# Layer norms, context product and FFN input of a sandwich layer, moved from a tail of four blocks of 512 tokens into the expert blocks and the scan loop, by groups of 256 tokens

## The chip, the core and the metric

The kernel runs on one core of a Trainium2 chip. The metric is device microseconds of one execution. A core has TensorE (PE, matmuls and transposes into PSUM), VectorE (DVE), ScalarE (ACT), GpSimd (POOL) and SyncE (SP, which here issues the DMAs). Each runs its own instructions strictly in the written order, and they meet through semaphores.

## The reference

2048 tokens of width 128 pass through four layers, each of which adds a layer norm of its result to x: a causal attention with a recurrent state, a mixture of experts (8 routed, 2 shared), a selective scan with a context product, and an FFN whose two experts are picked once for all tokens.

```python
x = x + _layernorm(attention(_layernorm(x)))
x = x + _layernorm(moe(_layernorm(x)))                     # experts of each token
# third layer, on xs = _layernorm(x):
delta = softplus(xs @ W_delta); B_sel = xs @ W_B; C_sel = xs @ W_C
h = h * exp(d_t * A) + (d_t * x_t) * b_t;  y_t = sum_n h[:, n] * c_t[n]
ssm = (y - mean) * rsqrt(var + 1e-5) * ln_gamma + ln_beta  # norm A
x = x + _layernorm(ssm @ W_ctx * context_scale)            # norm B
# fourth layer:
z = _layernorm(x)                                          # norm C
top_idx = top_k(z.mean over all 2048 tokens @ Wr, 2)       # one choice for all
x = x + _layernorm(weighted FFN(z) with W1, b1, W2, b2 of top_idx)
```

What matters here lies between the scan's y and the choice of the two FFN experts: norm A, the context product, norm B, the sum and norm C, for all 2048 tokens. The choice needs the mean over all of them, so no FFN work can start before the last token's z.

## The kernel before

Work goes by tiles of 128 tokens and by eight groups of 256 (`NG = 8`, `G = 256`). Attention takes one tile a slot (`attention_slot`). After slots 3, 5, ..., 15 comes the expert block of a group (`expert_group`, groups 0 to 6), the last one (group 7) after slot 16. In an expert block, each of ten steps does 12 matmuls of 256 columns (L1030 to L1032) into banks 0 to 3, two Silus on ACT (L1340), two products on DVE (L1681), and the second layer of the step before (L1010), which DVE adds (L1670).

The scan of a group is eight steps, each of two states. ACT writes the decays of a step into PSUM bank 6 or 7 (`decay_step`, L1204), DVE does the scan (L1564), POOL multiplies with C (`weighted`, L654) and, for groups 0 to 5, sums into y (`y_add`, `y_fold`). Steps 0 to 47 (groups 0 to 5) are spread over the slots, four a slot, two groups behind the experts. Steps 48 to 63 (groups 6 and 7) come after the last expert block, in a loop where DVE also makes the drive term (`drive_step`, L1550), and PE sums the products through the identity (L1072). I call that the late loop. `behind_scan` on ACT saves the state (L1214) and makes the decay two steps ahead.

Then comes the tail, in four blocks of 512 tokens (i = 0 to 3), software-pipelined over the engines: PE turns y into rows (`tail_in`, L1082), DVE takes the moments (`row_stats`, L1499 to L1506), POOL the power -0.5 (L732), ACT normalises (L1394), PE turns it back (L1095), ACT applies gamma and beta (L1419), PE multiplies with W_ctx (L1114), ACT copies the result out (L1403), and moments, power, sum (L1832), moments, power, normalisation, turn (L1107) and copy with a running sum (L1426) follow. The last copy releases the choice of the FFN experts (L1858 to L1868), the load of their weights, and the FFN (L1165 to L1167, L1141 to L1145). In the tail DVE also splits the FFN input into two parts (`split_tokens`, L1813 and L1815).

The order of every engine is written out by hand in the loops below; no scheduler moves anything.

## Time and profile before

| | |
|---|---|
| median of 3 runs | 750.41 us (749.21 to 751.91) |
| the profiled execution | 751.87 us, its span 750.1 us |
| mean granted TensorE clock | 0.939 of full speed |
| busy share | PE 86%, PEld 76%, DVE 68%, ACT 47%, POOL 42% |

Outside the span lie 1.8 us of the profiled execution. A busy share is an average over stages: attention with expert blocks up to 597 us, the late loop to 638 us, the tail to 679 us, the FFN to the end. What a row costs must be read within its stage.

### The profile page before, as it was taken

How to read it: one execution, taken by the hardware profiler on the slowest of the kernel's cores; microseconds unless marked ns; L12 is line 12 of the kernel's file. 1: busy time of each engine (PE TensorE's matmuls, PEld its weight loads, DVE VectorE, ACT ScalarE, POOL GpSimd, SP SyncE). 2: the span in 40 equal slices, each digit the busy share in tenths (PEclk: the TensorE clock that was granted, in tenths of full speed). 3: DMA queues.
4: the chain of work that ended last, by engine and by line, in shares of the span. 5: the costliest groups of instructions: out<-in, count | busy, mean ns of one | idle time of the engine just before them, and what ended most of it. 6: DMA issues, size and time to landing. Idle time of an engine off the chain costs nothing. (4 is left out here: it accounts for less than half of the span.)

```text
span 750.1 us, 18007 instructions
## 1 busy us (share of the span) xinstructions
PE 645.3 (86%) x6992; PEld 570.1 (76%) x6992; DVE 509.1 (68%) x1343; ACT 351.2 (47%) x803; POOL 316.7 (42%) x312
## 2 busy tenths in 40 slices
PE   4997999999999989998999999999976856545994
PEld 3886898889788978997898789888956733433773
DVE  6578464476667666766676577748667698566886
ACT  3531436454654356346734563556343453453451
POOL 3043001260664066416721771377055066231773
PEclk9999999999999999999999999999997977655998
DMA  9400000350224033303320441044015033001000
GB/s 306 129 16 16 2 1 17 86 129 1 55 88 117 2 94 80 84 3 101 100 57 2 118 99 41 6 126 111 17 31 225 1 93 135 0 1 57 1 29 28
DMA packets 35129, 48.86 MB, mean 65 GB/s; under 512 B 3810, under 2 KB 16740, under 8 KB 34660
## 3 DMA queue, kind: packets, MB, share of 16 engines
q1 hardware_dynamic: 35044, 47.71, 22.7%
q8 instruction: 56, 0.92, 0.5%
q14 instruction: 29, 0.24, 0.1%
HBM read 42.20 MB, written 1.31 MB: 58 GB/s over the span
## 5 line engine op out<-in xcount | busy, mean ns | idle before, releaser
L1260 ACT ACTIVATE arena<-bank 128x512 f32<-128x512 f32 x222 | 123.1, 594 | 101.2 <-PE bank L846 42.5
L1340 ACT ACTIVATE arena<-bank 128x256 f32<-128x256 f32 x160 | 61.5, 384 | 129.9 <-PE bank L1032 129.9
L1030 PE MATMUL bank<-arena_r,weights_r 128*128 128x256 f32 x320 | 98.3, 307 | 10.0 <-DVE arena L1681 7.9
L1681 DVE TENSOR_TENSOR arena<-bank,arena 128x256 f32<-128x256 f32 x160 | 67.1, 424 | 49.6 <-ACT arena L1340 48.8
L1701 DVE TENSOR_TENSOR arena<-bank,mask 128x512 f32<-128x512 f32 x128 | 80.0, 684 | 25.1 <-PE bank L869 19.2
L1032 PE MATMUL bank<-arena_r,weights_r 128*128 128x256 f32 x320 | 91.4, 286 | 0.0
L1031 PE MATMUL bank<-arena_r,weights_r 128*128 128x256 f32 x320 | 91.4, 286 | 0.0
L611 POOL TENSOR_TENSOR r_rstd<-r_var,neg_half 128x2 f32<-128x2 f32 (+1 forms) x16 | 14.4, 899 | 171.8 <-DVE r_var L1506 171.4
L1010 PE MATMUL bank<-w2T,arena 128*128 128x128 f32 x640 | 85.3, 276 | 0.3
L1010 PEld LDWEIGHTS bank<-w2T,arena 128*128 128x128 f32 x640 | 78.5, 192 | 1.8 <-DVE arena L1681 1.8
L1564 DVE TENSOR_TENSOR_SCAN hs<-bank,state,drive 128x256 f32<-128x256 f32 x96 | 66.6, 735 | 10.1 <-ACT bank L1204 7.8
L1030 PEld LDWEIGHTS bank<-arena_r,weights_r 128*128 128x128 f32 x320 | 62.0, 194 | 12.8 <-DVE arena L1681 9.3
L654 POOL TENSOR_TENSOR hc<-hs,bc_ring 128x512 f32<-128x512 f32 x42 | 53.8, 1281 | 35.2 <-DVE hs L1564 35.1
L637 POOL TENSOR_TENSOR drive<-dx,bc_ring 128x512 f32<-128x512 f32 x48 | 61.2, 1276 | 15.5 <-DMA bc_ring<-bc_rows 15.1
L1204 ACT ACTIVATE bank<-delta,negA 128x256 f32<-128x256 f32 x128 | 55.4, 473 | 22.3 <-DVE weights L1564 13.9
L1031 PEld LDWEIGHTS bank<-arena_r,weights_r 128*128 128x128 f32 x320 | 62.1, 194 | 0.0
L1032 PEld LDWEIGHTS bank<-arena_r,weights_r 128*128 128x128 f32 x320 | 62.0, 194 | 0.0
L1711 DVE TENSOR_TENSOR arena<-bank,arena 128x512 f32<-128x512 f32 x28 | 19.3, 690 | 53.4 <-PE bank L826 53.3
L661 POOL TENSOR_TENSOR y_sum<-y_sum,hc 128x512 f32<-128x512 f32 x42 | 53.5, 1273 | 0.9
L747 POOL TENSOR_TENSOR weights_r<-arena,weights_r 128x512 fp32r<-128x512 f32 x24 | 32.8, 1377 | 22.0 <-DVE weights_r L1917 22.0
L869 PE MATMUL bank<-arena 64*128 64x128 f32 x512 | 34.1, 283 | 6.2 <-DVE arena L1711 4.9
L854 PE MATMUL bank<-arena 64*128 64x128 f32 x512 | 34.2, 280 | 4.6 <-ACT arena L1260 4.6
(206 smaller groups left out, 1378.2 us busy)
## 6 DMA issues: line engine op xcount, KB each, us to landing
bc_ring<-bc_rows SPq DMA_DIRECT2D x48, 512.0 KB, 5.0
arena<-bc_rows SPq DMA_DIRECT2D x16, 512.0 KB, 10.7
arena<-arena SPq DMA_DIRECT2D x32, 128.0 KB, 5.0
x<-x_dram SPq DMA_DIRECT2D x4, 256.0 KB, 8.2
weights<-w1T_dram SPq DMA_DIRECT2D x1, 1024.0 KB, 5.8
weights<-w3T_dram SPq DMA_DIRECT2D x1, 1024.0 KB, 8.1
w2T<-w2T_dram SPq DMA_DIRECT2D x1, 1024.0 KB, 10.3
arena<-W_dram SPq DMA_DIRECT2D x4, 256.0 KB, 2.7
```

Source lines behind the costliest of these rows:

```text
L637: pool.tensor_tensor(pair(drive_of(j)), dx_twice(g), pair(bc_of(j)[:, 0]), ALU.mult)\
L654: pool.tensor_tensor(dst, hs_of(j), bc_of(j)[:, 1], ALU.mult).then_inc(hc_done, 1)
L1010: ins = pe.matmul(b[:, k * P:(k + 1) * P], hid[:, i % 2, m, k * P:(k + 1) * P], w2T[:, e, m, :], start=(k == 0 and m == 0 and i != 1), sto ...
L1030: pe.matmul(ab, w_hi[:, e, part_m], xg_hi, start=True, stop=False)
L1031: pe.matmul(ab, w_hi[:, e, part_m], xg_lo, start=False, stop=False)
L1032: ins = pe.matmul(ab, w_lo[:, e, part_m], xg_hi, start=False, stop=True)
L1204: ins = act.activation(bank[DECAY[j % 2]][:, u * G:(u + 1) * G], delta_of(g), ACT.Exp, scale=negA[:, 2 * n + u:2 * n + u + 1])
L1260: act.activation(dst, bank[bank_of(job)][:], ACT.Copy).then_inc(drained[bank_of(job)], 1)
L1340: act.activation(sil[:, m, :], bank[2 * m][:, 0:G], ACT.Silu).then_inc(sil_ready, 1)
L1564: dve.tensor_tensor_scan(pair(hs_of(j))[:, u], bank[DECAY[j % 2]][:, u * G:(u + 1) * G], pair(drive_of(j))[:, u], state[:, 2 * n + u:2 * n ...
L1681: dve.tensor_tensor(hid[:, i % 2, m, :], bank[2 * m + 1][:, 0:G], sil[:, m, :], ALU.mult)\
L1701: dve.tensor_tensor(dst, bank[bank_of(job)][:], mask[:], ALU.mult)\
```

## The change

The tail's work is cut by groups of 256 tokens instead of blocks of 512, and nearly all of it is placed earlier. In the expert block of group k (k = 2 to 7) part a of group k - 2 is done (turn of y, norm A, turn back, context product), and from k = 3 on part b of group k - 3 (norm B, sum, norm C, turn of the FFN input). Their PSUM results go to banks 6 and 7, which the decays use. Therefore ACT's decays of the third scan step of such a slot are made after the block and no longer before it. Part b of group 5 and both parts of group 6 go into the late loop, and only group 7 is done at the end, as one chain. `y_n` holds norm A's result before and after gamma; `ctx_v` and `x_ff` lie in `r_val`. POOL's powers follow in `tail_powers` after the gate's power, and in the late loop between the `weighted` steps.

```diff
+A_LATE, B_LATE = NG - 2, NG - 3
+A_BANKS = {False: (6, 7, 6), True: (2, 3, 4)}
+B_BANK = {False: 7, True: 3}
+def beside_experts(k):
+    a, b = k - 2, k - 3
+    return (a if 0 <= a < A_LATE else None), (b if 0 <= b < B_LATE else None)
...
+        y_n = sb("y_n", [P, G])
+        k_stats = sb("k_stats", [P, GT, 6])
+        k_mv = sb("k_mv", [P, GT, 2])
+        k_var, k_rstd, k_bias = [sb(n, [P, GT]) for n in ("k_var", "k_rstd", "k_bias")]
...
-        y_n, z_T, ctx_v = [part(2 * W).rearrange("p (b t) -> p b t", b=2) for i in range(3)]
-        x_ff = part(T).rearrange("p (t d) -> p t d", d=D)
+        ctx_v, x_ff = r_val[:, 0:GT, :], r_val[:, GT:2 * GT, :]
...
             group_sum(LATE - 1)
+            tail_powers(NG - 1)
             result_rstd(NG - 1)
             next_rstd(NG - 1)
+            first = (NG - 1) * NH
             for j in range(EARLY, NSTEP):
                 weighted(j)
...
+                if j == EARLY + 2:
+                    k_power(2 * B_LATE)
+                elif j == EARLY + 4:
+                    k_power(2 * B_LATE + 1)
+                elif j == first:
+                    y_power(NG - 2)
+                elif j == first + 3:
+                    k_power(2 * (NG - 2))
+                elif j == first + 4:
+                    k_power(2 * (NG - 2) + 1)
+            y_power(NG - 1)
+            k_power(2 * (NG - 1))
+            k_power(2 * (NG - 1) + 1)
...
+            def y_turn(g):
+                if g < LATE:
+                    pe.wait_ge(y_added, NH * (g + 1))
+                    pe.wait_ge(scan_done, 2 * STEPS[min(GT * (g + 3) + 1, NT + 1)][-1] + 2)
+                else:
+                    pe.wait_ge(yT_ready, g - LATE + 1)
+                if g:
+                    pe.wait_ge(ctx_drained, g)
+                if 0 < g <= B_LATE:
+                    pe.wait_ge(ffT_ready, g - 1)
...
+            def context(g):
+                pe.wait_ge(zT_ready, g + 1)
+                b = bank[A_BANKS[g >= A_LATE][2]]
+                for k in range(GT):
+                    ins = pe.matmul(b[:, k * P:(k + 1) * P], y_n[:, k * P:(k + 1) * P], W_ctx[:], start=True, stop=True)
+                ins.then_inc(ctx_filled, 1)
+            def ff_turn(g):
+                pe.wait_ge(x_ff_ready, g + 1)
+                if g < B_LATE or g >= A_LATE:
+                    pe.wait_ge(zT_ready, min(g + 2, NG) if g < B_LATE else g + 1)
+                turn_rows(bank[B_BANK[g >= B_LATE]], lambda k: x_ff[:, k, :], ffT_filled)
             def expert_group(g):
+                a, b_part = beside_experts(g)
+                last = g == NG - 1
                 for i in range(NE):
                     e = ORDER[i]
                     for m in range(2):
...
                         expert_out(g, i - 1)
                     else:
                         logits(g)
+                    if a is not None:
+                        if i == (4 if last else 1):
+                            y_turn(a)
+                        elif i == (8 if last else 6):
+                            yn_turn(a)
+                        elif i == 8:
+                            context(a)
+                    if b_part is not None and i == NE - 1 and not last:
+                        ff_turn(b_part)
                 expert_out(g, NE - 1)
+                if last:
+                    context(a)
+                    ff_turn(b_part)
...
-            for j in range(EARLY, NSTEP):
+            def state_sum(j):
...
+            first = (NG - 1) * NH
+            for j in range(EARLY, first):
+                state_sum(j)
+            ff_turn(B_LATE)
+            y_turn(NG - 2)
+            for j in range(first, NSTEP):
+                if j == first + 2:
+                    yn_turn(NG - 2)
+                elif j == first + 3:
+                    context(NG - 2)
+                elif j == NSTEP - 1:
+                    ff_turn(NG - 2)
+                state_sum(j)
+            y_turn(NG - 1)
+            yn_turn(NG - 1)
+            context(NG - 1)
+            ff_turn(NG - 1)
...
-                behind(2)
+                if s not in EXPERTS_AFTER:
+                    behind(2)
...
+            def context_copy(g):
+                act.wait_ge(ctx_filled, g + 1)
+                if g:
+                    act.wait_ge(r_scaled, g)
+                act.activation(ctx_v, bank[A_BANKS[g >= A_LATE][2]][:, 0:G].rearrange("p (k d) -> p k d", k=GT), ACT.Copy,
+                               scale=ctx_scale[:, 0:1]).then_inc(ctx_drained, 1)
...
             def expert_group(g):
+                a, b_part = beside_experts(g)
+                last = g == NG - 1
                 for i in range(NE):
                     for m in range(2):
                         act.wait_ge(ab_filled, 2 * NE * g + 2 * i + m + 1)
                         if i:
                             act.wait_ge(hid_ready, 2 * NE * g + 2 * i + m - 1)
                         act.activation(sil[:, m, :], bank[2 * m][:, 0:G], ACT.Silu).then_inc(sil_ready, 1)
+                    if a is not None:
+                        if i == (7 if last else 5):
+                            y_normed(a)
+                        elif i == (9 if last else 7):
+                            y_scaled(a)
+                    if b_part is not None and i == (9 if last else 8):
+                        ff_normed(b_part)
                 act.preload_act_table_set("natural_log_exp_and_others")
+                if a is not None:
+                    context_copy(a)
+                if b_part is not None:
+                    ff_copy(b_part)
+                if a is not None:
+                    act.wait_ge(ctx_drained, a + 1)
+                    act.wait_ge(zT_ready, a + 1)
+                if b_part is not None:
+                    act.wait_ge(ffT_ready, b_part + 1)
...
-                    for j in STEPS.get(s, [])[3:]:
+                    for j in STEPS.get(s, [])[2:]:
...
-            for j in late[4:]:
+            for j in late[4:6]:
+                behind_scan(j)
+            ff_normed(B_LATE)
+            for j in late[6:]:
                 behind_scan(j)
             decay_step(NH * (NG - 1))
             decay_step(NH * (NG - 1) + 1)
+            ff_copy(B_LATE)
             def y_out(g):
                 act.wait_ge(yacc_done, NH * (g + 1) - EARLY)
                 act.activation(group_T(g), bank[NG - 1 - g][:, 0:G], ACT.Copy).then_inc(yT_ready, 1)
+            y_out(NG - 2)
             for j in range((NG - 1) * NH, NSTEP):
                 behind_scan(j)
-                if j % NH == 4:
-                    y_out(NG - 2)
+                if j % NH == 1:
+                    y_normed(NG - 2)
+                elif j % NH == 2:
+                    y_scaled(NG - 2)
+                elif j % NH == 3:
+                    context_copy(NG - 2)
+                elif j % NH == 5:
+                    ff_normed(NG - 2)
+            ff_copy(NG - 2)
...
+            y_normed(NG - 1)
+            y_scaled(NG - 1)
+            context_copy(NG - 1)
+            ff_normed(NG - 1)
+            act.preload_act_table(ACT.Gelu)
+            ff_copy(NG - 1)
...
+            def context_moments(g):
+                dve.wait_ge(ctx_drained, g + 1)
+                row_stats(tail, [ctx_v[:, k, :] for k in range(GT)], k_stats, k_mv, k_var, k_var_ready)
+            def context_sum(g):
+                rows = [x[:, GT * g + k, :] for k in range(GT)]
+                dve.wait_ge(k_rstd_ready, 2 * g + 1)
+                for k in range(GT):
+                    ins = dve.scalar_tensor_tensor(out=rows[k], in0=ctx_v[:, k, :], scalar=k_rstd[:, k:k + 1],
+                                                   in1=rows[k], op0=ALU.mult, op1=ALU.add)
+                ins.then_inc(r_scaled, 1)
+                dve.wait_ge(r_scaled, g + 1)
+                row_stats(tail, rows, k_stats, k_mv, k_var, k_var_ready)
...
             def expert_group(g):
+                a, b_part = beside_experts(g)
+                late = 2 if g == NG - 1 else 0
                 for i in range(NE):
                     for m in range(2):
                         dve.wait_ge(sil_ready, 2 * NE * g + 2 * i + m + 1)
...
                         route_weights(g)
                     if i >= 2:
                         add_result(g, i - 2)
+                    if a is not None:
+                        if i == 3 + late:
+                            y_moments(a)
+                        elif i == 4 + late:
+                            y_shift(a)
+                    if b_part is not None:
+                        if i == (6 if late else 5):
+                            context_moments(b_part)
+                        elif i == (7 if late else 6):
+                            context_sum(b_part)
+                        elif i == (8 if late else 7):
+                            ff_shift(b_part)
...
+                if i == 2:
+                    context_moments(B_LATE)
+                elif i == 4:
+                    context_sum(B_LATE)
+                elif i == 5:
+                    ff_shift(B_LATE)
             delta_sum(NG - 1)
             dve.wait_ge(delta_ready, NG)
             dve.tensor_tensor(dx_of(NG - 1), delta_of(NG - 1), group_T(NG - 1), ALU.mult).then_inc(dx_ready, 1)
             drive_step((NG - 1) * NH)
             for j in range((NG - 1) * NH, NSTEP):
+                n = j % NH
                 if j + 1 < NSTEP:
                     drive_step(j + 1)
                 scan_step(j)
+                if n == 0:
+                    y_moments(NG - 2)
+                elif n == 1:
+                    y_shift(NG - 2)
+                elif n == 3:
+                    context_moments(NG - 2)
+                elif n == 4:
+                    context_sum(NG - 2)
+                elif n == 5:
+                    ff_shift(NG - 2)
...
+            y_moments(NG - 1)
+            split_tokens(0)
+            y_shift(NG - 1)
+            split_tokens(1)
+            split_tokens(2)
+            context_moments(NG - 1)
+            context_sum(NG - 1)
+            ff_shift(NG - 1)
```

DVE's order in the last expert block (group 7), from the step in which the gate's weights are taken. `arena` holds the products of the hidden layer and the sum over experts, `combine` the weights of the experts. Before:

```order
L1681 TENSOR_TENSOR arena<-bank,arena 128x256 x2
L1670 SCALAR_TENSOR_TENSOR arena<-bank,combine,arena 128x128 x2
L1681 TENSOR_TENSOR arena<-bank,arena 128x256 x2
L1670 SCALAR_TENSOR_TENSOR arena<-bank,combine,arena 128x128 x2
L1681 TENSOR_TENSOR arena<-bank,arena 128x256 x2
```

And now:

```order
L1813 TENSOR_TENSOR arena<-bank,arena 128x256 x2
L1766 SCALAR_TENSOR_TENSOR arena<-bank,combine,arena 128x128 x2
L1775 SCALAR_TENSOR_TENSOR y_bias<-y_mv,y_rstd 128x2
L1595 BN_STATS k_stats<-r_val 128x6 x2
L1599 BN_AGGR k_mv<-k_stats 128x2 x2
L1602 TENSOR_SCALAR k_var<-k_mv 128x2
L1813 TENSOR_TENSOR arena<-bank,arena 128x256 x2
L1766 SCALAR_TENSOR_TENSOR arena<-bank,combine,arena 128x128 x2
L1795 SCALAR_TENSOR_TENSOR x<-r_val,k_rstd,x 128x128 x2
L1595 BN_STATS k_stats<-x 128x6 x2
L1599 BN_AGGR k_mv<-k_stats 128x2 x2
L1602 TENSOR_SCALAR k_var<-k_mv 128x2
```

The moments and the sum stand between the sum of one expert step and the products of the next. In the other blocks they stand two steps earlier for part a and one for part b.

DVE's order in group 7's half of the late loop, around its fourth and fifth scan step. `weights` holds drive and state rows there, `dx` and `arena` what the drive is made of. Before:

```order
L1550 TENSOR_TENSOR weights<-dx,arena 128x512
L1564 SCALAR_TENSOR_TENSOR weights<-bank,state,weights 128x256 x2
L1550 TENSOR_TENSOR weights<-dx,arena 128x512
L1564 SCALAR_TENSOR_TENSOR weights<-bank,state,weights 128x256 x2
L1550 TENSOR_TENSOR weights<-dx,arena 128x512
L1564 SCALAR_TENSOR_TENSOR weights<-bank,state,weights 128x256 x2
```

And now:

```order
L1646 TENSOR_TENSOR weights<-dx,arena 128x512
L1660 SCALAR_TENSOR_TENSOR weights<-bank,state,weights 128x256 x2
L1595 BN_STATS k_stats<-r_val 128x6 x2
L1599 BN_AGGR k_mv<-k_stats 128x2 x2
L1602 TENSOR_SCALAR k_var<-k_mv 128x2
L1646 TENSOR_TENSOR weights<-dx,arena 128x512
L1660 SCALAR_TENSOR_TENSOR weights<-bank,state,weights 128x256 x2
L1795 SCALAR_TENSOR_TENSOR x<-r_val,k_rstd,x 128x128 x2
L1595 BN_STATS k_stats<-x 128x6 x2
L1599 BN_AGGR k_mv<-k_stats 128x2 x2
L1602 TENSOR_SCALAR k_var<-k_mv 128x2
```

Here DVE's moments read what ACT copies out of the context product of group 6 (`r_val` is `ctx_v`).

PE's order in the late loop, from the sums of group 6 on (`weights` with `ident` is one sum, two instructions a scan step). Before, the sums of both groups stand in one piece, and the first turn of the tail follows:

```order
L1048 MATMUL bank<-xT,W_BC 32x256
L1052 MATMUL bank<-xT,W_delta 128x256
L1072 MATMUL bank<-weights,ident 128x256 x32
L1082 MATMUL bank<-ident,xT 128x128 x8
L1095 MATMUL bank<-ident,arena 128x128 x4
```

And now:

```order
L1161 MATMUL bank<-weights,ident 128x256 x16
L798 MATMUL bank<-ident,r_val 128x128 x2
L798 MATMUL bank<-ident,xT 128x128 x2
L1161 MATMUL bank<-weights,ident 128x256 x4
L798 MATMUL bank<-ident,y_n 128x128 x2
L1161 MATMUL bank<-weights,ident 128x256 x2
L1081 MATMUL bank<-W_ctx,y_n 128x128 x2
L1161 MATMUL bank<-weights,ident 128x256 x8
```

The context product of group 6 now stands behind the sum of the third scan step of group 7 (the x2 row).

## Rows read from the trace of the kernel before

**Rows 1.** The page's busy times, and two groups of instructions of the expert blocks.

```profile
PE 645.3 (86%) x6992; PEld 570.1 (76%) x6992; DVE 509.1 (68%) x1343; ACT 351.2 (47%) x803; POOL 316.7 (42%) x312
...
L1340 ACT ACTIVATE arena<-bank 128x256 f32<-128x256 f32 x160 | 61.5, 384 | 129.9 <-PE bank L1032 129.9
```

**Rows 2.** Busy time by stretch (an expert block, late loop, tail): us, engines, clock, DMA.

```profile
520.00:545.00 25.00, 23.92 (x202) 23.54 (x202) 18.12 (x56) 8.92 (x22) 4.49 (x4) 1.00 0.17 41
...
597.00:638.00 41.00, 23.30 (x70) 14.89 (x70) 36.44 (x64) 18.60 (x56) 25.81 (x18) 0.75 0.33 104
638.00:679.00 41.00, 18.99 (x80) 15.29 (x80) 25.54 (x140) 21.38 (x50) 12.14 (x12) 0.59 0.00 0
```

**Rows 3.** The chain that ended last, from the scan's end through the tail: start, us, what.

```profile
636.45 1.15 PE bank L1072 x4
...
637.62 0.39 ACT xT L1384
...
641.58 1.52 ACT arena L1394 x4
...
643.14 1.11 PE bank L1095 x4
...
645.12 2.09 PE bank L1114 x8
...
676.58 1.28 ACT L1424
...
677.87 0.70 ACT xT L1426 x2
```

**Rows 4.** DVE in time, norms of two tiles: start, us, what, idle before.

```profile
597.22 0.49 DVE L1499 BATCH_NORM_STATS2 r_stats<-moe_out 128x6 f32<-128x128 f32 x2
...
598.02 0.17 DVE L1506 TENSOR_SCALAR r_var<-r_mv 128x2 f32<-128x2 f32 x1
...
600.61 0.59 DVE L1613 SCALAR_TENSOR_TENSOR x<-moe_out,r_rstd,x 128x128 f32<-128x128 f32 x2
```

**Rows 5.** POOL in time: two powers, and two products of the late loop.

```profile
547.17 0.70 POOL L611 TENSOR_TENSOR r_rstd<-r_var,neg_half 128x2 f32<-128x2 f32 x1 [19.64 <-DVE r_var L1506]
...
598.26 1.09 POOL L611 TENSOR_TENSOR r_rstd<-r_var,neg_half 128x2 f32<-128x2 f32 x1 [18.24 <-DVE r_var L1506]
...
621.23 1.26 POOL L654 TENSOR_TENSOR weights<-weights,arena 128x512 f32<-128x512 f32 x1 [3.88 <-DVE weights L1564]
...
628.20 1.63 POOL L654 TENSOR_TENSOR weights<-weights,arena 128x512 f32<-128x512 f32 x1 [0.26 <-PE bank L1072]
```

**Rows 6.** PE in time, at and in the expert block of group 6.

```profile
515.31 0.44 PE L758 MATMUL bank<-ident,xn 128*128 128x128 f32 x2
...
525.37 0.39 PE L1030 MATMUL bank<-arena_r,weights_r 128*128 128x256 f32 x1 [1.04 <-DVE arena L1681]
...
536.21 1.06 PE L1010 MATMUL bank<-w2T,arena 128*128 128x128 f32 x8
537.02 0.36 PE L1030 MATMUL bank<-arena_r,weights_r 128*128 128x256 f32 x1
...
538.53 1.06 PE L1010 MATMUL bank<-w2T,arena 128*128 128x128 f32 x8
```

**Rows 7.** DVE in time, in the same block.

```profile
536.10 0.42 DVE L1681 TENSOR_TENSOR arena<-bank,arena 128x256 f32<-128x256 f32 x1 [0.52 <-ACT arena L1340]
...
537.30 0.61 DVE L1670 SCALAR_TENSOR_TENSOR arena<-bank,combine,arena 128x128 f32<-128x128 f32 x2
```

**Rows 8.** ACT in time, behind group 6's expert block.

```profile
548.47 1.08 ACT L1260 ACTIVATE arena<-bank 128x512 f32<-128x512 f32 x2 [2.39 <-PE bank L812]
```

**Rows 9.** DVE in time, the late loop.

```profile
619.16 0.69 DVE L1550 TENSOR_TENSOR weights<-dx,arena 128x512 f32<-128x512 f32 x1 [0.80 <-DMA arena<-bc_rows]
...
621.70 1.35 DVE L1550 TENSOR_TENSOR weights<-dx,arena 128x512 f32<-128x512 f32 x1 [0.54 <-issue]
```

198 lines of the change are left out of this document (68 added, 130 removed).

## The prediction

> **What bounds the kernel now.** I read the busy times first. PE leads with 645.3 of 750.1 us [rows 1], but the shares by stretch show that this holds for a part only: in an expert block PE is busy 23.9 of 25 us and DVE 18.1, in the late loop DVE 36.4 of 41 and PE 23.3, and in the tail no engine is over 25.5 of 41 [rows 2]. So there are three stages with three limits: PE before 597 us, DVE in the late loop, and in the tail the latency of a chain over four engines. The chain of waits, read next, tells what the tail costs: it goes from the copy of group 7's y at 637.62 us to the end of the last FFN-input copy at 678.57 us (677.87 + 0.70), 40.95 us, over nearly every kind of row that the change touches [rows 3]. Last I read the engines in time, for the gaps that moved work could fill.
>
> **The tail.** What is removed is this stretch but for group 7. The chain that stays, for two tiles, step by step; where the rows are for four, I take half of the variable part. Copy of y with its semaphore 0.44 (637.62 to the next step) [rows 3]. Turn 0.6 (four take 1.11 at the tail's clock) [rows 2, 3]. Moments 0.97 (597.22 to 598.02 + 0.17) and 0.08 to POOL [rows 4, 5]. Power 0.7 [rows 5]. `split_tokens(0)` stands ahead of `y_shift` on DVE, and is not hidden in full: I put 0.9 for it. Shift 0.16, normalisation 0.8 (four take 1.52), semaphore 0.1, turn 0.6, gamma and beta 0.43 (a copy of 256 columns takes 0.38 [rows 1]), context product 1.05 (half of 2.09), copy 0.45, moments 1.05, power 0.75, sum 0.6 [rows 4], moments 1.05, power 0.75, shift 0.2, normalisation 0.85, table load 1.28 (it covers the last turn) and the copy with its running sum 0.55. The sum is 14.4 us, so the tail gives 26.6 back. From both sides: with no loss to the split and powers of 0.7 it is 13, with powers of 1.09 each (the other value of the same instruction, taken beside DVE work [rows 5]) and no overlap 17. The second and third split (2.2 us) lie beside the normalisation, turn and context product, and what follows the last copy is unchanged.
>
> **The expert blocks.** PE sets the pace there: a step takes 2.32 us (536.21 to 538.53) and no PE gap stands in it [rows 6]. So PE's added work counts in full, but for `y_turn` in blocks 2 to 6: PE waits 1.04 us for DVE's routing ahead of the third step, and the turn stands just before it [rows 6]; if DVE were sooner there, it would cost 0.44 a block. A turn of two tiles takes 0.44, the context product's four passes 0.41 (eight of the second layer take 0.81, 536.21 to 537.02) [rows 6]. Block 2: 0.85; blocks 3 to 6: 1.29 each; block 7: two turns, 0.88, as the rest stands behind its last matmul. That makes 6.9 us.
>
> On DVE a step holds two products of 0.42 and a sum of 0.61, and DVE idles 0.52 before the first product [rows 7]. There is as much slack on PE's side: the product is done at 536.52, and PE takes its bank again at 537.02 [rows 6, 7]. So insertions of up to 1.0 us cost nothing: both moments (0.97) and the shifts. `context_sum` takes 0.59 + 0.97 = 1.56 and is 0.5 too long, of which the turn of y_n in the same step covers most; I put 0.2 for it in five blocks. In block 7 three insertions follow in a row without such cover: 0.6. DVE's part is 1.3 us (with block 2's nothing), from 0 to 3.8 a block if nothing at all were hidden (0.97 + 0.16 + 0.97 + 1.56 + 0.16). ACT idles 0.81 before a Silu in the mean (129.9 by 160 [rows 1]), 1.6 a step, so its 0.8 for a normalisation fits. Behind the block ACT has a table load and one decay, and then waits 2.39 us for PE [rows 8]; the change adds two copies (0.8), the second decay with its state copy (1.0) and short self-waits, some 2.0 us (a copy of 256 columns is 0.38 [rows 1], the decay's pair I estimate from two of these with an overlap at 0.8), all within that gap. Without cover it would be 2.0 a block, 12 in all. Behind block 7 the decays of the late loop come about 0.3 us late. POOL is idle for most of each block, and what queues behind its powers there is the next group's power. Blocks in all: 6.9 + 1.3 + 0.3 = 8.5, from 5 (turns at half of the row's latency, no DVE loss) to 13.
>
> **The late loop.** Here DVE is the bound, some 1.9 us a step (POOL, which follows it step for step, takes 0.26 + 1.63 [rows 5]), and each insertion counts unless a wait covers it.
> Group 5's part b: 0.97 + 1.56 + 0.16 = 2.7, less 0.8 in which DVE waited for the broadcast of group 7's rows [rows 9] (the DMAs are issued at the same points, and `bc_copy` keeps its place). The drive that follows each moment now falls into POOL's product instead of ahead of it: a drive is 1.35 us while POOL's product of 621.23 runs and else 0.69 [rows 5, 9]. That product ends 0.26 + 1.26 = 1.5 after the scan, the moments 0.97 after it, so the first drive loses 0.55; behind `context_sum` I put 0.35. That is 1.9 + 0.9 = 2.8.
> Group 6: `y_moments` waits 0.8 for copy and turn of y and takes 0.95, but this fills a gap of 0.54 and the blocked drive (0.66) at 621.70 [rows 9]: +0.5. `y_shift` 0.1. Then the wait that I consider the step to look for: `context_moments` stands behind the fourth scan, and its input is far. From the end of the second scan (t): ACT's decay and normalisation to t + 1.9, turn to t + 2.5, gamma and beta behind the decay of the third step to t + 3.4; but PE's context product stands behind the sum of the third scan step, which waits for POOL's product (scan done at t + 2.0, then 0.26 + 1.63 [rows 5]) and takes 1.15 [rows 3]: t + 5.0. Product and copy end at t + 6.2. DVE has finished its fourth scan at t + 3.9 and stands for 2.3 us, with all later scans queued behind it. So 2.3 + 0.95 = 3.3. `context_sum` 1.5 and a blocked drive 0.5; shift 0.1. Group 6: 0.5 + 0.1 + 3.3 + 2.0 + 0.1 = 6.0.
> The late loop grows by 8.8 us; from 4.5 (the wait hidden, drives not blocked) to 12 (every insertion followed by a blocked drive, 0.66 more each).
>
> On the blocked drive, the Trainium skill, SBUF — State Buffer, section "Who interferes with whom", states that a DVE instruction with two SBUF inputs and a GpSimd instruction that reads SBUF exclude each other for a whole instruction, and that issue order decides who waits. By that rule, the trace agrees (1.35 against 0.69 us), and it speaks against placing moments between scan and drive, as the drive loses its first place.
>
> **The sum.** -26.6 + 8.5 + 8.8 = -9.3 us. The profiled execution of 751.87 us becomes 742.6; it is 1.46 above the median, so on the scale of the runs shown it is 741.1, and I say 741.0.
>
> **Rivals.**
> 1. *DVE's queue sets the expert blocks.* If the 1.0 us of slack a step is not there, since the insertions come in neighbouring steps and each product then waits behind them, each block pays DVE's work instead of PE's gaps. For it speaks that DVE is already busy 18.1 of 25 us [rows 2]; against it the 0.52 idle in each step [rows 7]. DVE's insertions are 3.8 us a block, 1.0 in block 2, 20 in all, plus PE's 6.9, plus the late loop 8.8, less 26.6: +9 us at full price, 760. It decides the sign from 17.8 us over the blocks, 3 us each. At half price it is 750 and within the noise.
> 2. *The late wait is covered.* Should PE reach the context product earlier, or ACT's copy, DVE doesn't stand; the drives are not blocked either. Late loop 4.5, result 736.7. For it: the estimate of t + 5.0 rests on a sum of 1.15, which in the middle of the loop may be 0.8. Against it: the written order puts the product behind POOL's result in any case.
> 3. *The late loop pays more.* Waits of ACT's y copy and context copy delay the decays too, ACT being in order, and DVE stands at each insertion: 12 to 13 there, 745.
> 4. *The changed banks hold up the slots.* The decays of two scan steps are now made after the block, and if the copies behind them come after PE needs them, each of the six blocks pays up to 2.0 us: 741 + 8 = 749. Against it stands the gap of 2.39 [rows 8].
> 5. *The change does nothing for the tail*, since the chain after it waits for something else. I find nothing: the last copy alone releases the choice of experts, and the weights' load waits for that choice.
>
> **How the numbers follow.** Forecast (within 4 us of 741) 0.55; rival 2 0.15; rival 3 0.12; rival 4 0.06; rival 1 0.10 (half of it slower, the rest near no change); rival 5 0.02. The likeliest gives 741.0. The range takes the lower bound of both costs nearly (-26.6 + 5 + 4.5 = -17.1, 733) with a tail of 13 at 732, and above rivals 3 and 4: 749. A measurement here tells about 0.3%, 2.3 us, from no change. Faster than 748.2: 0.84 (forecast, rivals 2 and 3, half of 4 and a bit of 1). Within: 0.07. Slower: 0.09.
>
> **What would show it.** In the changed profile: from the copy of group 7's y to the last copy of the FFN input 13 to 17 us instead of 40.95. Late loop: DVE idle about 2.3 us ahead of the moments of group 6's context, released by ACT, and DVE's last scan about 9 us later relative to the end of block 7. Expert blocks of groups 3 to 6 longer by 1.3 to 1.7 us each, with PE still without gaps in its steps but for the routing; a gap of PE before L1107 released by DVE's product would be rival 1. ACT still idle before the first copy behind a block, now some 0.8 us; none would be rival 4. I am wrong in the main step if the tail stays above 20 us, and wrong in a cost if the blocks or the late loop grow by more than 13 or 12.

## The result and the profile after

The changed kernel took 740.79 us (median of 4 runs, 737.98 to 742.28) and the kernel before, on the same chip, 751.16 (4 runs, 749.21 to 752.65): a ratio of 0.986, 95% interval 0.982 to 0.990. The forecast was 741.0. The profiled execution of the changed kernel took 742.28 us with a span of 740.5, that of before 751.87 with 750.1. I compare these two first, stage by stage, and then look at whether each stage came out as the prediction said.

The stages are cut at instructions that both traces have: ScalarE's first Silu table load (start of the first expert block), its table load behind the last block, the copy of group 7's y, and the end of the last copy of the FFN input.

| stage | before, us | after, us | difference | forecast |
|---|---|---|---|---|
| up to the first expert block | 87.27 | 89.37 | +2.1 | 0 |
| blocks 0 to 7 with the slots between | 507.61 | 512.40 | +4.8 | |
| from there to the copy of group 7's y (late loop) | 42.74 | 53.04 | +10.3 | |
| those two together | 550.35 | 565.44 | +15.1 | +17.3 |
| tail, to the end of the last copy | 40.95 | 14.1 | -26.8 | -26.6 |
| behind it | 71.5 | 71.6 | 0 | 0 |

The cut behind block 7 lies before some work of ScalarE that the change puts there; at VectorE's first moments behind the block, which the prediction used (597.22 us in rows 4), block 7's end is 3.6 us later relative to the start, and the late loop 51.93 us instead of 40.40: +3.6 and +11.5, where the prediction had +8.5 and +8.8. The start-up is 86.4 to 89.4 us in the profiled executions of all kernels here, changed or not; its +2.1 is no effect of the change.

Busy time of the changed kernel by stretch, to be read beside rows 2: us, then busy us and instructions of TensorE, its weight loads, VectorE, ScalarE and GpSimd, the granted TensorE clock, the DMA share and GB/s. The first two stretches are the late loop, the third is the tail:

```profile
602.90:628.00 25.10, 12.99 (x40) 8.74 (x40) 24.58 (x54) 14.11 (x43) 15.72 (x12) 0.73 0.39 119
628.00:655.00 27.00, 15.37 (x43) 10.97 (x42) 18.98 (x42) 10.22 (x32) 14.66 (x11) 0.68 0.13 47
655.00:669.00 14.00, 3.04 (x10) 1.71 (x10) 6.69 (x26) 4.67 (x10) 2.20 (x3) 0.59 0.00 0
```

In its first half VectorE is busy all the time, 24.58 of 25.10 us; in the second it is not (18.98 of 27), nor is any other engine. So the late loop has a stretch, as the prediction said, in which VectorE waits. The next rows show it. VectorE in time, changed kernel, group 6's parts between the scans of the last group (start, us, line, operation, idle time before and what ended it):

```profile
630.22 0.67 DVE L1602 TENSOR_SCALAR y_var<-y_mv 128x2 f32<-128x2 f32 x1
630.80 0.68 DVE L1646 TENSOR_TENSOR weights<-dx,arena 128x512 f32<-128x512 f32 x1
...
635.25 1.38 DVE L1660 TENSOR_TENSOR_SCAN weights<-bank,state,weights 128x256 f32<-128x256 f32 x2
640.23 0.49 DVE L1595 BATCH_NORM_STATS2 k_stats<-r_val 128x6 f32<-128x128 f32 x2 [3.60 <-ACT r_val L1419]
...
643.05 1.59 DVE L1795 SCALAR_TENSOR_TENSOR x<-r_val,k_rstd,x 128x128 f32<-128x128 f32 x2
```

The wait ahead of `context_moments(6)` is there, released by ScalarE's copy of the context as forecast, but it is 3.60 us and not 2.3. The sum of the context takes 1.59 us where rows 4 had 0.59 for a sum of two tiles. In the first row, the last instruction of `y_moments` takes 0.67 us and not the 0.17 of rows 4: it ends at 630.89, with GpSimd's product that started ahead of it, and the drive behind it takes 0.68, unblocked. The product:

```profile
629.60 1.26 POOL L670 TENSOR_TENSOR weights<-weights,arena 128x512 f32<-128x512 f32 x1 [2.99 <-DVE weights L1660]
```

TensorE in the same stretch shows why the copy came late:

```profile
630.92 1.13 PE L1161 MATMUL bank<-weights,ident 128*128 128x256 f32 x4 [1.63 <-POOL weights L670]
634.61 2.08 PE L1161 MATMUL bank<-weights,ident 128*128 128x256 f32 x4 [2.56 <-POOL weights L670]
636.48 0.63 PE L798 MATMUL bank<-ident,y_n 128*128 128x128 f32 x2
636.91 1.92 PE L1161 MATMUL bank<-weights,ident 128*128 128x256 f32 x4
638.62 1.06 PE L1081 MATMUL bank<-W_ctx,y_n 128*128 128x128 f32 x4
...
649.41 3.78 PE L1161 MATMUL bank<-weights,ident 128*128 128x256 f32 x8 [2.79 <-POOL weights L670]
652.99 0.64 PE L798 MATMUL bank<-ident,r_val 128*128 128x128 f32 x2
653.41 1.36 PE L1161 MATMUL bank<-weights,ident 128*128 128x256 f32 x4
```

The same four passes take 1.13 us at 630.92 and 2.08 at 634.61, behind a gap of 2.56: this is the lower level of TensorE's clock (1.2 instead of 2.4 GHz, granted clock 0.68 over the stretch). The turn of y_n ended at 637.1, 4.3 us after the second scan (632.78), against 2.5 in the prediction. Some 0.7 of this is not the clock: in the written order the turn stands behind the sum of the second scan step, which waits for GpSimd until 634.56, and 2.5 left no room for that sum. As an estimate, a sum of 1.0 and a turn of 0.4 behind it, at the higher level, would end 3.2 us after the scan. From 634.61 to the end of the context product TensorE has no gap. The wait is 1.3 us longer for it. At the end, the copy of y (654.81) stands 4.0 us behind VectorE's last scan (650.82).

TensorE in the expert block beside which group 4's context product lies, to be read beside rows 6:

```profile
539.70 1.06 PE L1050 MATMUL bank<-w2T,arena 128*128 128x128 f32 x8
540.60 0.38 PE L798 MATMUL bank<-ident,y_n 128*128 128x128 f32 x2
540.73 0.36 PE L1107 MATMUL bank<-arena_r,weights_r 128*128 128x256 f32 x1
...
542.24 1.06 PE L1050 MATMUL bank<-w2T,arena 128*128 128x128 f32 x8
543.32 0.39 PE L1107 MATMUL bank<-arena_r,weights_r 128*128 128x256 f32 x1
...
544.86 1.06 PE L1050 MATMUL bank<-w2T,arena 128*128 128x128 f32 x8
545.75 0.61 PE L1081 MATMUL bank<-W_ctx,y_n 128*128 128x128 f32 x4
546.12 0.36 PE L1107 MATMUL bank<-arena_r,weights_r 128*128 128x256 f32 x1
...
548.53 0.38 PE L798 MATMUL bank<-ident,r_val 128*128 128x128 f32 x2
548.75 1.14 PE L1050 MATMUL bank<-w2T,arena 128*128 128x128 f32 x8
```

TensorE has next to no gap here, as forecast. But what an insertion costs is not the duration in its row, most of which lies beside the next instruction. It is how much later the next first-layer matmul starts behind the second layer's x8 than the 0.81 us of rows 6 (536.21 to 537.02). With the turn of y_n it is 1.03 (539.70 to 540.73), so the turn costs 0.22; with the context product 1.26 (544.86 to 546.12), so that costs 0.45. Behind `context_sum`, where TensorE has no insertion, it is 1.08 (542.24 to 543.32): VectorE's product came 0.27 late.

### The profile page after: what moved, and what is told of

Same layout as the page of the kernel before. It is cut to its first block and busy times, and to the rows that moved or that the text cites. A ratio compares the mean times of both kernels' runs of the same rounds, so it can differ in the third digit from the quotient of the medians.

```text
span 740.5 us, 18081 instructions
## 1 busy us (share of the span) xinstructions
PE 643.7 (87%) x6992; PEld 571.1 (77%) x6992; DVE 511.2 (69%) x1363; ACT 354.9 (48%) x819; POOL 323.0 (44%) x324
## 5 line engine op out<-in xcount | busy, mean ns | idle before, releaser
L1050 PE MATMUL bank<-w2T,arena 128*128 128x128 f32 x640 | 86.9, 279 | 0.2
L1050 PEld LDWEIGHTS bank<-w2T,arena 128*128 128x128 f32 x640 | 80.1, 195 | 1.2 <-DVE arena L1813 0.9
L627 POOL TENSOR_TENSOR r_rstd<-r_var,neg_half 128x2 f32<-128x2 f32 (+1 forms) x12 | 10.4, 863 | 96.8 <-DVE r_var L1602 96.4
L909 PE MATMUL bank<-arena 64*128 64x128 f32 x512 | 34.1, 283 | 6.2 <-DVE arena L1855 4.8
L1542 ACT ACTIVATE arena<-bank,b1s 128x512 f32<-128x512 f32 x32 | 22.1, 690 | 34.2 <-PE bank L1231 33.5
```

The lines of the kernel that those rows point to most:

```text
L1050: ins = pe.matmul(b[:, k * P:(k + 1) * P], hid[:, i % 2, m, k * P:(k + 1) * P], w2T[:, e, m, :], start=(k == 0 and m == 0 and i != 1), sto ...
```

## Experiments

The table sums up the kernels of this section, from one profiled execution of each and its median: which kernel, time from the first Silu table load to the table load behind block 7, late loop from there to the copy of y, tail to the end of the last copy, the rest; all in us. The ratio is to the runs of the kernel before in the same series.

| kernel | blocks and slots | late loop | tail | rest | median | ratio, 95% interval |
|---|---|---|---|---|---|---|
| before | 507.6 | 42.7 | 41.0 | 71.5 | 751.2 | 1 |
| after | 512.4 | 53.0 | 14.1 | 71.6 | 740.8 | 0.986 (0.982 to 0.990) |
| again | 512.7 | 53.0 | 14.1 | | 737.6 | 0.984 (0.980 to 0.987) |
| pe_order | 510.0 | 52.0 | 13.4 | | 736.7 | 0.982 (0.979 to 0.986) |
| both | 512.2 | 50.4 | 14.4 | | 737.3 | 0.983 (0.980 to 0.986) |
| cbias_before | 503.6 | 42.5 | | | 746.8 | 0.996 (0.994 to 0.999) |
| decays_before | 507.7 | 41.9 | | | 751.2 | 1.001 (0.999 to 1.003) |
| late_bare | 512.7 | 41.1 | 29.5 | 71.5 | 743.4 | 0.990 (0.988 to 0.993) |
| best1 | 508.8 | 50.3 | 14.4 | 71.6 | 734.0 | 0.979 (0.976 to 0.981) |
| best2 | 508.4 | 49.7 | 14.1 | 71.6 | 732.5 | 0.976 (0.974 to 0.978) |
| best3 | 506.9 | 51.5 | | | 734.5 | 0.979 (0.977 to 0.982) |
| best4 | 507.1 | 50.3 | 14.6 | 72.9 | 736.3 | 0.982 (0.980 to 0.984) |
| best5 | 506.9 | 50.4 | 13.3 | 71.1 | 731.7 | 0.975 (0.972 to 0.978) |
| best6 | 508.7 | 49.7 | | | 733.1 | 0.976 (0.973 to 0.979) |

**The same kernel again (again).** The changed kernel, unchanged, to see which of the stages repeat.

> The changed kernel once more, as the base of the other runs. Theory R (a race for the port between DVE's one-column bias and POOL's next product decides about 1 us in each pair of attention slots): its executions spread over several us, around 741 (738 to 743), and the number of blocked bias instructions (1.22 us instead of 0.16) in the profiled one is anywhere from 0 to 6, not necessarily the 2 of the first profile. Rival F (the change itself fixes that order): again 2 blocked ones, at the same places.

Late loop and tail repeat to 0.1 us. The blocks do not: the fourth (group 3) took 30.53 us in the first trace and 28.63 here, and the slots between the blocks differ in one place by 1.0. The median, 737.6, is 3 us below that of the first series, and the ratio is 0.984 beside 0.986. Three biases were blocked and not two, as theory R allows and rival F does not.

**What made the slots shorter (cbias_before).** The slots between the blocks, with no norm of the tail in them, were 6.1 us shorter in the changed kernel (291.8 and 285.7 us), which the prediction had not seen. Part of it is one instruction of VectorE, the one-column bias of the context norms, which takes longer in one trace than in the other. The kernel before with this instruction alone rewritten, so that the scale comes as a per-partition operand and not as a second input tensor:

```
- dve.scalar_tensor_tensor(out=c_bias[...], in0=c_mv[:, 0:1], scalar=-1.0, in1=c_rstd[...], op0=mult, op1=mult)
+ dve.tensor_scalar(c_bias[...], c_mv[:, 0:1], c_rstd[...], -1.0, mult, mult)
```

> The kernel before with one edit: DVE's one-column bias of the row norm takes one tensor input and a scalar pointer instead of two tensor inputs from SBUF. Theory R: the bias can no longer be shut out by POOL's product, so no instance takes 1.22 us; PE's gap of 0.72 us ahead of the second half of the scores in slots 6 to 14 goes, and the kernel gains 0.7 to 1.0 us in each of five pairs of slots (slots 6 to 14 and the one behind each), 3.5 to 5 us: about 746.5. Rival G (the gap of PE comes from ACT's own load and not from the bias): the bias is short, PE's gap stays, and the time is within 1 us of 750.5.

GpSimd's product in the kernel before, and VectorE's instruction beside it:

```profile
347.10 1.26 POOL L637 TENSOR_TENSOR drive<-dx,bc_ring 128x512 f32<-128x512 f32 x1
...
347.16 1.23 DVE L1540 SCALAR_TENSOR_TENSOR c_bias<-c_mv,c_rstd 128x1 f32<-128x1 f32 x1 [1.51 <-POOL c_rstd L606]
```

In the changed kernel, one slot where the race goes the other way:

```profile
351.77 0.16 DVE L1636 SCALAR_TENSOR_TENSOR c_bias<-c_mv,c_rstd 128x1 f32<-128x1 f32 x1 [1.53 <-POOL c_rstd L622]
...
351.96 1.27 POOL L653 TENSOR_TENSOR drive<-dx,bc_ring 128x512 f32<-128x512 f32 x1 [0.23 <-DMA bc_ring<-bc_rows]
```

And rewritten, in the kernel before:

```profile
347.87 0.21 DVE L1540 TENSOR_SCALAR c_bias<-c_mv,c_rstd 128x1 f32<-128x1 f32 x1 [1.53 <-POOL c_rstd L606]
```

One column takes 0.16 us, or 1.23 when it comes 0.06 us behind a product of GpSimd and both have two inputs in SBUF. In all three slots of this execution where the bias won, GpSimd's product had waited 0.2 to 0.4 us for the DMA of the broadcast rows, and so came second. In the kernel before it lost in all five pairs of slots looked at, in the changed one in two, in its repetition in three. Rewritten it took 0.21 everywhere, and each pair of slots fell from 45.04 to 44.05 us. The prediction named the rule: the Trainium skill, SBUF — State Buffer, section "Who interferes with whom", has such a pair exclude each other, with issue order deciding who waits. The trace agrees, and shows that the price is up to the whole other instruction even for a single column. The whole kernel gained 0.36% (ratio 0.996, 0.994 to 0.999), 746.8 us where the theory said about 746.5.

**The order of the decays (decays_before).** The changed kernel issues the decays of the third scan step behind the expert block. Here this alone is done to the kernel before:

```
-                behind(2)
+                if s not in EXPERTS_AFTER:
+                    behind(2)
...
-                    for j in STEPS.get(s, [])[3:]:
+                    for j in STEPS.get(s, [])[2:]:
```

> The kernel before, with one thing of the change alone: the decays of the third scan step are issued by ScalarE behind the expert block instead of ahead of it. Theory that this order is what shortened the slots: each pair of slots with an expert block behind it becomes 0.5 to 0.6 us shorter where its one-column bias is blocked in both kernels, and the block behind it longer by about as much (block 1, which carries no part, grew by 0.53 in the changed kernel), so that the whole comes out at 749 to 751 beside 749 to 751 of the kernel before, a ratio of 0.998 to 1.002. Rival, that the move is a gain of its own: pairs 0.6 shorter, blocks unchanged, the whole 3 to 4 us shorter (ratio 0.995). The difference of the expert blocks 2 to 7 between this kernel and the changed one is then the price of the parts of the norms in them alone: 7 to 9 us if the term of the prediction was right about the blocks themselves, under 5 if the blocks were overestimated too.

The pairs of slots whose bias is blocked fell from 45.04 to 44.47, one whose bias is free came out at 43.47, and the blocks of groups 1, 2 and 4 to 6 grew by 0.2 to 0.7 us each. In the sums of this one trace the slots are 4.1 us shorter, 1.0 of it by the free bias, and the blocks 4.2 longer, 2.2 of it in block 3. So the move alone gave some 3.1 in the slots and took 2.2 in the blocks, and the median did not move (1.001, 0.999 to 1.003).

This kernel gives the price of the parts in the blocks by themselves, as it has the moved decays without them. Blocks 2 and 4 to 6 took 27.17, 27.57, 27.56 and 27.21 us here and 27.93, 28.29, 28.37 and 28.03 in best1 below, where the parts are in: 0.72 to 0.82 each. The gap in which TensorE waits for the routing differs from trace to trace. Counted from the end of that gap to the end of the block, the parts cost 0.65 us in block 2 and 0.94 in each of blocks 3 to 6, which is what the rows of TensorE above add up to (0.22 + 0.45, and 0.27 behind the sum). The slots did not grow against decays_before (44.44 and 44.45 us a pair with the bias blocked, 44.46 and 44.47 there), so the turn of the FFN input, the last insertion of a block, cost nothing to be seen. Block 3 took 29.28 without any part in it, so that most of its outlier (30.53 in the changed kernel) belongs to something else, the routing. VectorE in the changed kernel, and TensorE behind it:

```profile
307.66 1.32 DVE L1736 TENSOR_TENSOR hit<-logit,top 128x16 f32<-128x16 f32 x1
309.02 1.19 DVE L1737 TENSOR_TENSOR hit<-hit,rank 128x16 f32<-128x16 f32 x1
```

```profile
311.34 0.39 PE L1107 MATMUL bank<-arena_r,weights_r 128*128 128x256 f32 x1 [1.85 <-DVE arena L1813]
```

These comparisons take 0.17 us elsewhere; in decays_before's block 3 they took 1.02 and 1.18. They lost the same race twice in a row, and TensorE's gap for the routing became 1.85 us instead of 0.89 (group 6's block). Some 1.4 us later its matmuls ran at the lower clock for 3.3 us, which cost 1.6. In decays_before the gap was 1.76 us, and the clock fell behind it too.

**The wait in the late loop (pe_order, both).** In pe_order TensorE makes the context product of group 6 ahead of the sum of the third scan step, and that group's last turn behind the last sum; ScalarE's last two copies are swapped to match:

```
                 if j == first + 2:
                     yn_turn(NG - 2)
-                elif j == first + 3:
                     context(NG - 2)
-                elif j == NSTEP - 1:
-                    ff_turn(NG - 2)
                 state_sum(j)
             y_turn(NG - 1)
+            ff_turn(NG - 2)
```

> In the late loop group 6's context product is moved ahead of the sum of group 7's third scan step on PE, and the turn of group 6's FFN input behind group 7's last sum (ACT's two copies swapped to match). Theory Q (what DVE waits for stands in PE's written order behind sums that PE does at half clock): DVE's wait ahead of group 6's context moments falls from 3.6 us to about 2.4, and the time from DVE's last scan to the copy of y of group 7 from 4.1 to about 3: 2 to 3 us less than the changed kernel. Rival L (the wait is the latency of the steps before, decays, normalisation, turn, and not PE's order): the wait stays above 3.3 and the time within 0.7 us of the changed kernel.

In the kernel called both, VectorE's moments, sum and shift of group 6, GpSimd's powers and ScalarE's normalisation come one scan step later on top of that:

```
-                elif n == 3:
+                elif n == 4:
                     context_moments(NG - 2)
```

> As the run with PE's new order, and on DVE the moments, sum and shift of group 6's context stand one scan step later each (POOL's powers and ACT's normalisation of that part too). Theory Q: a scan step of 1.9 us fills the wait, so DVE waits below 1 us there, and the late loop is 4 to 5 us shorter than in the changed kernel (51.9 us from the end of block 7 to the copy of y of group 7), the whole about 736.5. Rival L2 (what is saved at the wait is lost at the end, since the later part b then stands ahead of the last sums and copies): late loop at most 2 us shorter, the whole 739 or more.

VectorE's wait ahead of these moments, in the one and in the other:

```profile
636.74 0.49 DVE L1593 BATCH_NORM_STATS2 k_stats<-r_val 128x6 f32<-128x128 f32 x2 [2.64 <-ACT r_val L1417]
```

```profile
636.43 0.49 DVE L1593 BATCH_NORM_STATS2 k_stats<-r_val 128x6 f32<-128x128 f32 x2 [1.02 <-ACT r_val L1417]
```

From the changed kernel to both, 2.58 us less waiting goes with a late loop shorter by 2.7 (53.0 to 50.4): the wait is on the path, microsecond for microsecond. That is less than the 4 to 5 us of theory Q and nearer to rival L2 (at most 2). For pe_order alone the agreement (0.96 less waiting, loop 1.0 shorter) is in part chance: the time from VectorE's last scan to the copy of y fell from 4.0 to 3.2 as well, and a new wait of 1.07 us stands ahead of `y_moments` (627.34), behind sums that ran at the lower clock (see the last section). In the medians the two kernels cannot be told from the repetition of the changed one (0.982 and 0.983 against 0.984), as blocks and start-up vary by more.

**The late loop without parts (late_bare).** Group 5's second part and all of group 6 are moved behind the last scan, on all engines, one after the other ahead of group 7.

> The changed kernel without anything between the scan steps of the late loop: the second part of group 5 and all of group 6 come behind the last scan and the last copy of y, one after the other, ahead of group 7's own. Theory that these parts are the whole of the late loop's growth: from the end of the last expert block to the last copy of y 40 to 41 us, as in the kernel before (40.4; 51.9 in the changed kernel), and a tail longer by 17 to 24 us (group 6 pays the 14 us of a group alone, the part of group 5 some 5). Rival, that something else of the change (the block's end with VectorE's parts, the clock) holds some of it: 43 us or more. The whole is expected at 744 to 752.

The late loop is 41.1 us, 11.9 less than in the changed kernel. Against the kernel before, the cut at the table load misleads, as that load comes later in the block in kernels with parts; from VectorE's first moments behind the block it is 40.0 us, and 40.4 in the kernel before. So the parts are the whole of its growth of 12 us. At the end instead, they made the tail longer by 15.4 us (29.5 against 14.1; 17 to 24 had been expected). Hiding these three parts in the late loop was thus worth 3.5 us and no more. TensorE's clock differs too. Twelve microseconds late in the loop, in this kernel and then in best1 below, which has the parts in it:

```profile
628.00:640.00 12.00, 9.18 (x30) 5.24 (x28) 11.12 (x22) 4.48 (x15) 10.38 (x8) 0.90 0.09 34
```

```profile
628.00:640.00 12.00, 9.73 (x26) 7.04 (x26) 10.79 (x25) 5.13 (x15) 8.30 (x7) 0.60 0.00 0
```

Without the insertions the sums follow each other at 1.9 us or less and the granted clock is 0.90; with them it is 0.60. (Taken as the last 12 us ahead of the copy of y in each, it is 0.91 and 0.64.)

**A kernel out of these (best1).** The changed kernel with the edits of both and the bias of cbias_before.

> The changed kernel with three edits: the context product of group 6 ahead of the sum of the third last-group step and its turn behind the last sum; VectorE's, GpSimd's and ScalarE's parts of group 6 one scan step later; and the bias of the context norms in the slots with the scale as a per-partition operand instead of a second input. Theory that the three are independent: late loop 50.4 us from the table load behind the last block to the last copy of y (53.0 in the changed kernel), no one-column bias over 0.3 us in the slots, two to three pairs shorter by 1.0 each; together 4 to 5 us less than the changed kernel, 733 to 736, a ratio to the kernel before of 0.976 to 0.981. Rival, that a pair which gains 1.0 by its bias loses it again in the block behind it: 735 to 738.

Late loop 50.3 as forecast, no bias over 0.21 us in the slots, all five pairs at 43.46 to 43.48. With 734.0 us (0.976 to 0.981) it is faster than the changed kernel in its first series (0.982 to 0.990); the interval of the repetition (0.980 to 0.987) it just touches. It came out as the theory had it, 733 to 736.

**Keeping TensorE's clock up (best2).** After each sum of the last group's steps but the last two, eight matmuls whose result nobody reads:

```
+                if j < NSTEP - 2:
+                    for k in range(8):
+                        pe.matmul(bank[MISC][:, 0:P], ident[:], ident[:], start=True, stop=True)
```

> The same kernel with eight matmuls of 128 columns more on TensorE after each sum of the last group's steps but the last two; their results go to a bank that nobody reads. Theory that TensorE's half clock (1.2 GHz) costs the late loop: the two last sums take 1.15 us per four passes instead of 1.9 to 2.1, and from VectorE's last scan to the copy of y it is 1.0 to 1.8 us less, the context product and the turns of the tail too run at the full clock while it holds, so 1.5 to 3 us less than the kernel without them. Rival, that the added matmuls stand in the way of the sums and of the turns, or that the clock stays at its lower level all the same: late loop the same or up to 3 us longer, sums still at 2 us per four passes.

TensorE at the end of the late loop, best1 and then best2:

```profile
642.02 3.78 PE L1161 MATMUL bank<-weights,ident 128*128 128x256 f32 x8 [3.30 <-POOL weights L670]
```

```profile
640.84 1.95 PE L1177 MATMUL bank<-ident 128*128 128x128 f32 x16
642.63 1.89 PE L1161 MATMUL bank<-weights,ident 128*128 128x256 f32 x8
```

Eight passes in 1.89 us instead of 3.78, and a granted clock of 1.00 over the last 24.6 us. Yet the time from VectorE's last scan to the copy of y fell from 3.87 to 3.10 us, by 0.8 and not by 1.0 to 1.8, and the late loop by 0.7, as the eight matmuls hold TensorE themselves. They take 1.95 us, with a sum 2.65, and the sums of best2 start 2.65 us apart (632.03, 634.68, 637.33, 639.98, 642.63): TensorE had become the one that sets the pace. The interval of the ratio overlaps that of best1; the 0.7 is from one pair of traces.

**Parts behind the drives (best3).** best2 with VectorE's inserted parts in the late loop behind the following step's drive instead of ahead of it.

> The kernel with the four edits (order of TensorE, parts of group 6 a step later, bias of the slots, matmuls beside the last group's sums), and in the late loop VectorE's inserted moments and sums behind the drive of the following step instead of ahead of it. Theory of the prediction, that a drive behind an inserted moment is blocked by GpSimd's product and costs 0.66 more: four to five drives win it back, late loop 2 to 3 us shorter than without this edit (49.7 there), whole 729.5 to 731. Rival, read from the last traces, where the drives behind moments took 0.68 and not 1.35: nothing is blocked there, the only blocked parts are the two sums of the context (1.6 against 0.6), and these stay blocked behind a drive as well: late loop 49 to 51, whole 732 to 734.

Its late loop was longer, 51.5 against 50.3 in best4, whose late loop is otherwise the same. The drives behind moments had not been blocked (0.68 us at 630.80 in the changed kernel), as the last of the moments had already waited for the end of GpSimd's product. Instead the shifts, behind a drive, now come while it runs:

```profile
616.56 1.22 DVE L1775 SCALAR_TENSOR_TENSOR k_bias<-k_mv,k_rstd 128x2 f32<-128x2 f32 x1
...
629.13 1.23 DVE L1775 SCALAR_TENSOR_TENSOR y_bias<-y_mv,y_rstd 128x2 f32<-128x2 f32 x1
```

against 0.13 in best2. It is the bias of the slots over again, two columns wide.

**The clock in the tail (best4, best5).** best2 with such matmuls also in the tail's gaps and ahead of the FFN, 14, 36, 8, 10 and 24 of them, and in best5 10, 25, 4, 8 and 17.

> The kernel with the four edits (order of TensorE, parts of group 6 a step later, bias of the slots, matmuls beside the last group's sums), and matmuls of 128 columns to a bank that nobody reads in the gaps of TensorE behind the late loop as well (14, 36, 8, 10 and 24 of them, ahead of the turns, the choice of experts and the first FFN product). Theory that the half clock there costs: the turns and the context product 0.44 and 0.71 us instead of 0.69 and 1.22, and the first some twenty products of the FFN 0.23 us apart instead of 0.43, so 0.8 less in the tail and up to 4 less behind it: whole 728 to 730. Rival, that the first FFN products wait for the split of the weights by VectorE and GpSimd anyway, which comes pass by pass, so that the clock there is hidden: 0 to 1 us, 731.5 to 732.5; or that the added matmuls stand in the way: slower than 732.5.

> The kernel with the four edits, and the matmuls in TensorE's gaps behind the late loop cut to what the gaps hold (10, 25, 4, 8 and 17 instead of 14, 36, 8, 10 and 24; one took 0.23 us in the last trace, where they held up the last turn by about 1 us and the first FFN product by about 2). Theory: with these held-up stretches gone, the full clock is worth 0.3 to 0.8 in the tail and 1.5 to 2 behind it (the first FFN products 0.23 us apart, less the waits for the split of the weights that then show): 728 to 731. Rival, that the full clock is worth nothing there because the products wait for the split of the weights: 732 to 733, with TensorE's gaps ahead of the second layer's products as long as what the clock saves.

best4 was slower than best2 by 3.8 us in the median: the 36 matmuls ran 8.2 us in a gap of 5.9 and held up the last turn, and those ahead of the FFN held its first product until 668.51. Cut to size, the tail is 13.3 us instead of 14.1, and the rest 71.1 instead of 71.6. In the median best5 has 731.7, between the theory (728 to 731) and the rival (732 to 733). That the rest gains 0.5 only, while the first FFN products follow each other at 0.23 us instead of 0.43, is what the rival said. TensorE in best5:

```profile
669.73 0.50 PE L1215 MATMUL bank<-weights_r 128*128 128x512 f32 x1 [1.06 <-DVE weights_r L2027]
...
674.57 0.47 PE L1215 MATMUL bank<-weights_r 128*128 128x512 f32 x1 [1.26 <-POOL weights_r L787]
```

The split of the weights by VectorE and GpSimd had been hidden by the lower clock, and is the bound as soon as the clock is up. best5 is the fastest kernel of this study, 731.7 us, 0.975 (0.972 to 0.978); best2's interval overlaps.

**The sum of the context from a bank (best6).** best5, with groups 6 and 7's context scaled in place in its bank instead of copied to SBUF.

```
+        def ctx_of(g):
+            return bank[A_BANKS[True][2]][:, 0:G].rearrange("p (k d) -> p k d", k=GT) if g >= A_LATE else ctx_v
```

> The same kernel, and the context products of groups 6 and 7 scaled in place in their bank instead of copied to SBUF, so that VectorE's sum with the tokens reads one input from a bank and one from SBUF. Theory that the sum of 1.6 us in the late loop is 0.6 of work and 1.0 of being blocked by GpSimd's product, because both read SBUF: the sum takes 0.6 to 0.65, late loop 1.0 shorter than without this edit, the whole 1 us less. Rival, that its length comes from something else (three operands with a scale by row, as it is 0.6 only where GpSimd idles by chance): still 1.5 to 1.6, no change.

VectorE's sum in best5, and in best6:

```profile
635.08 1.60 DVE L1804 SCALAR_TENSOR_TENSOR x<-r_val,k_rstd,x 128x128 f32<-128x128 f32 x2
```

```profile
637.96 0.58 DVE L1809 SCALAR_TENSOR_TENSOR x<-bank,k_rstd,x 128x128 f32<-128x128 f32 x2
```

The instruction did what the theory said, 0.58 us beside the same product of GpSimd (638.13 to 639.40). The kernel did not get faster (0.976 and 0.975). Its late loop, 49.7, is that of best2, which has the same late loop but for this edit; best5's 50.4 holds 0.7 of the clock that has nothing to do with it (see the last section). From VectorE's last scan to the copy of y it is 3.1 us in best2 and best5 and 4.1 in best6:

```profile
641.57 2.62 POOL L673 TENSOR_TENSOR weights<-weights,arena 128x512 f32<-128x512 f32 x2 [0.82 <-DVE weights L1674]
...
645.05 1.89 PE L1166 MATMUL bank<-weights,ident 128*128 128x256 f32 x8
```

GpSimd has finished both products at 644.19, but TensorE is still in the eight added matmuls until 645.05. The microsecond that VectorE gained was lost in TensorE's queue, by these two traces. Fewer added matmuls, which should give it back, were not tried.

## Why the prediction was right in the total, and where not

**Tail.** 14.1 us against 14.4. The chain is the one the prediction walked through, and in the same order. In the changed kernel `split_tokens(0)` takes VectorE from 656.61 to the shift at 657.67, where 0.9 was put.

**Expert blocks: the step that was mis-sized.** Forecast +8.5, from 5 to 13; measured net +3.6, below the lower bound. Two things went into this. First, the term for TensorE's work (6.9) took the duration in a row for the time by which a turn delays the engine: 0.44 where the trace has 0.22, and 0.44 for the turn of the FFN input, which cost nothing to be seen. The product (0.41 forecast, 0.45) and the loss behind `context_sum` (0.2 forecast, 0.27) were right. Behind the gap for the routing, blocks 3 to 6 grew by 0.94 us each (1.5 forecast), block 2 by 0.65 and block 7 by 0.70 (1.5 forecast): 5.1 in all, where TensorE's and VectorE's terms had 8.2. In the traces the reading would have been there: the x8 of rows 6 at 536.21 are listed with 1.06 us, and the next instruction starts 0.81 later.

Second, three things moved that the prediction did not price. The slots became 6.1 us shorter: 3.0 by three biases that GpSimd did not block (two in the repetition, one in late_bare), which is a race with a DMA's arrival in it and not a merit of the change, and the rest by the moved decays, 0.6 from each pair of slots. TensorE's gaps for the routing ended 1.3 us later in sum, counted from the starts of their blocks, as the moved decays push some of this back. And the clock fell behind such a gap in blocks 3 and 7 of this trace, 1.6 us each, in block 7 alone in the repetition; in the kernel before it fell behind none. These three come to -1.6 us in this trace and make the rest of the way from 8.5 to 3.6. The moved decays were named only as a risk (rival 4). ScalarE's gap behind the block shrank to 0.50 [rows 8: 2.39], so rival 4 was 0.5 us from coming true.

**Late loop: too small by 3.** Forecast +8.8 (4.5 to 12), measured +11.5; late_bare shows that the parts are all of it. By VectorE's times against late_bare, group 5's part cost 1.8 (2.8 forecast), as it also covered a wait of 1.29 for the broadcast; group 6's parts 8.7 (6.0), of which the wait with its moments is 4.6 (3.3), the sum with its moments 2.5 (2.0), and `y_moments` 1.4 (0.5; the gap it should fill was gone, and its last instruction was blocked for 0.5); and 1.4 (0 forecast) at the end, between the last scan and the copy of y, where group 6's turn and the lower clock stand. Of that end 0.8 came back in best2, with the clock up. The step that failed is the time of TensorE's pieces on the way to the context moments. They were read at the clock of the loop before the change, and with the insertions the clock was at its lower level there (1.13 and then 2.08 us for the same four passes); and the turn of y_n was put at t + 2.5 without the second step's sum, which stands ahead of it. The drives that I had blocked behind each moment were not. What was blocked was the last instruction of the moments, by 0.5 us where GpSimd's product ran beside it (0.68 at 613.07 and 0.67 at 630.22, 0.17 at 641.03 with GpSimd idle), and the sum, by 1.0 us each time.

**The total.** 741.0 against 740.79 came about because blocks and slots were 4.9 us too dear and the late loop 2.7 too cheap, and 2.1 us of start-up in this one execution filled the rest. That these cancelled to 0.2 us is luck: the repetition of the same kernel has a median of 737.6. Tail, bound of each stage and the wait to look for were right; the sizes of two terms out of three, the blocked drives and the place of the turn were not.

**Rivals.** Rival 1 (VectorE's queue sets the blocks): it does not; TensorE's steps have 0.27 us behind `context_sum` and no more. Rival 2 (wait covered): the opposite. Rival 3 (late loop 12 to 13): near in the late loop (11.5), but not in its 745 us.
